# Attention scores as float32 products on 32-row strips, with twelve experts held in SBUF, in a two-layer attention and MoE kernel

### What does this kernel compute?

```python
x = x + attn_a(layernorm(x))    # 16 heads of 16, RoPE, causal softmax over 1024 keys
x = x + moe(layernorm(x))       # 16 experts, top 2, capacity 128, inner width 176, and a shared expert of 352
x = x + attn_b(layernorm(x))    # the same shapes, another RoPE table and other weights
x = x + moe(layernorm(x))       # the same expert weights again

# attention, for each head:
scores = q @ k.T / sqrt(16); scores = where(causal, scores, -inf)
out    = softmax(scores) @ v            # then all heads @ Wo
# moe, for each expert e on the tokens sent to it:
expert_out = (silu(buf @ w_gate[e]) * (buf @ w_up[e])) @ w_down[e]
```

### What was edited?

Scores are now float32 products of 16 rows (17 in pass 2, the last one being the shift), each head of a group on its own 32 rows of the array. Splits, stacks and their copies go; q and k are padded to 32 values a head, transposed four heads at a time (eight transposes a tile), and copied by ACT. A pass 1 unit covers all keys of a tile, up to 1024, over two PSUM banks, with one maximum; two such spans alternate. Pass 2 uses three single banks and ACT takes one head's 512 columns at a time. The shift is one DMA of the negated maxima. Twelve experts have space of their own and are loaded once, at the start; four are loaded into the arena after the last group of each layer. The q and k projection has one PSUM bank instead of two.

```diff
-TILE_UNITS = [[] for _ in range(NT)]
...
-        if keys > HALF:
-            TILE_UNITS[t].append((j, t, 0, HALF, False))
-            TILE_UNITS[t].append((j, t, HALF, keys - HALF, True))
...
+TILE_UNITS = [[(j, t, (t + 1) * P) for j in (2, 3, 0, 1)] for t in range(NT)]
...
+        def expert(e):
+            return kept[:, e, :] if e < KEPT else lent[:, e - KEPT, :]
...
+        def pass1_span(n):
+
+            first = 2 * (n % 2)
+            return banks[:, first:first + 2, :].rearrange("p b n -> p (b n)")
...
         def pass2_bank(use):
-            return 3 + 2 * (use % 2)
+            return 4 + use % 3
...
+            for e in range(KEPT):
+                load_expert(e)
...
-                    for part in range(PARTS):
-                        sp.dma_start(qk_st[SR + part:SR + part + 1, g, 0], shift[:, part, :]).then_inc(shift_loaded, 16)
-                    if g > 0:
-                        load_experts(l, g - 1)
...
+                    sp.wait_ge(s2_read, turn_of(l, g) + 1)
+                    sp.dma_start(qT[HD:P:ROWS, g, :], negmax[:, :]).then_inc(shift_loaded, 16)
+
+                sp.wait_ge(pv_done, (l + 1) * NG * NS)
+                for e in range(KEPT, E):
+                    load_expert(e)
...
+            def copy_qk(l, t):
+                i = l * NT + t
+                act.wait_ge(qT_done, i + 1)
+                nc.scalar.copy(qT[:, :, t * P:(t + 1) * P], bank(6).rearrange("p (g s) -> p g s", g=NG)).then_inc(qT_read, 1)
+                act.wait_ge(kT_done, i + 1)
+                nc.scalar.copy(kT[:, :, t * P:(t + 1) * P], bank(7).rearrange("p (g s) -> p g s", g=NG)).then_inc(kT_read, 1)
...
-                for pair in range(2):
-                    u = use_of(l, g, s, pair)
+                for j in range(GH):
+                    u = use_of(l, g, s, j)
                     act.wait_ge(s2_done, u + 1)
-                    nc.scalar.activation(probs(n, pair)[:, :, 0:width], banks[:, pass2_bank(u):pass2_bank(u) + 2, 0:width],
+                    nc.scalar.activation(probs(n, j // 2)[:, j % 2, 0:width], bank(pass2_bank(u))[:, 0:width],
                                          ACT.Exp, scale=HD ** -0.5).then_inc(s2_read, 1)
...
-                if on_diagonal:
-                    nc.vector.tensor_tensor_reduce(
-                        out=dump[:, n % 2, 0:width], in0=scores, in1=mask[:, HALF - width:HALF], scale=1.0, scalar=NEG,
-                        op0=ALU.add, op1=ALU.max, accum_out=rowmax[:, m, j, t:t + 1]).then_inc(s1_read, 1)
-                else:
-                    nc.vector.tensor_reduce(out=rowmax_a[:, m, j, t - NT // 2:t - NT // 2 + 1], in_=scores,
-                                            axis=AX.X, op=ALU.max).then_inc(s1_read, 1)
...
+                nc.vector.tensor_tensor_reduce(
+                    out=dump[:, n % 2, 0:width], in0=pass1_span(n)[:, 0:width], in1=mask[:, S - width:S], scale=1.0, scalar=NEG,
+                    op0=ALU.add, op1=ALU.max, accum_out=rowmax[:, m, j, t:t + 1]).then_inc(s1_read, 1)
...
             def pass1_unit(l, g, n, unit):
...
+                rows = head_rows(j, HD)
...
+                if n >= 2:
+
+                    pe.wait_ge(s1_read, n - 1)
+                span = pass1_span(n)
+                for first in range(0, width, HALF):
+                    end = min(first + HALF, width)
+                    last = nc.tensor.matmul(span[:, first:end], qT[rows, g, t * P:(t + 1) * P], kT[rows, g, first:end],
+                                            start=True, stop=True)
+                last.then_inc(s1_done, 1)
...
+            def pass2(l, g, s, j):
...
+                rows = head_rows(j, HD + 1)
+                if u >= 3:
+
+                    pe.wait_ge(s2_read, u - 2)
+                nc.tensor.matmul(bank(pass2_bank(u))[:, 0:width], kT[rows, g, kt * P:(kt + 1) * P],
+                                 qT[rows, g, q0:q0 + width], start=True, stop=True).then_inc(s2_done, 1)
```

More of the change, by code:

```diff
@@ L44 @@
 NG = NH // GH
[L45 to L48, removed]
+ROWS = 32
 VW = 32
@@ L62 @@
 EXPERT_WORDS = KT * 2 * I + 2 * H
-GROUP_WORDS = GH * S
-FREED = [min(E, (g + 1) * GROUP_WORDS // EXPERT_WORDS) for g in range(NG - 1)] + [E]
+KEPT = 12
 STEPS = [(0, 0), (0, 1), (0, 2), (0, 3), (1, 0), (1, 4), (1, 5), (1, 6), (1, 7), (1, 1), (1, 2), (1, 3)]
@@ L116 @@
 WORK = np.cumsum([0] + [columns(x)[1] + STEP_FIXED for x in STEPS])
-KEYS = np.cumsum([0] + [u[3] + UNIT_FIXED for u in ALL_UNITS] * (NG - 1))
-EARLY = 18
+KEYS = np.cumsum([0] + [u[2] + UNIT_FIXED for u in ALL_UNITS] * (NG - 1))
+EARLY = 12
 EARLIEST = 2
@@ L164, in build, with wgu_of, wd_of @@
         oT = norms[:, :].rearrange("p (g s) -> p g s", g=NG)
[L166 to L169, removed]
-        GUW = KT * 2 * I
[L171 to L175, removed]
+        QW = NG * S
+        arena = sb("arena", [P, 2 * QW])
+        qT = arena[:, 0:QW].rearrange("p (g s) -> p g s", g=NG)
+        kT = arena[:, QW:2 * QW].rearrange("p (g s) -> p g s", g=NG)
+        hsT = arena[:, 0:3 * S].rearrange("p (m s) -> p m s", m=3)
+        v_x = sb("v_x", [P, NT, NH, VW])
+        GUW = KT * 2 * I
+        kept = sb("kept", [P, KEPT, EXPERT_WORDS])
+        lent = arena[:, 3 * S:3 * S + (E - KEPT) * EXPERT_WORDS].rearrange("p (e w) -> p e w", e=E - KEPT)
+        def expert(e):
+            return kept[:, e, :] if e < KEPT else lent[:, e - KEPT, :]
+        def wgu_of(e):
+            return expert(e)[:, 0:GUW].rearrange("p (k n) -> p k n", k=KT)
+        def wd_of(e):
+            return expert(e)[0:IH, GUW:EXPERT_WORDS].rearrange("p (k n) -> p k n", k=2)
+        stage = sb("stage", [P, 8 * 2 * H])
         rope_a = [stage[:, 1024 * b:1024 * b + 512] for b in range(2)]
         rope_b = [stage[:, 1024 * b + 512:1024 * b + 1024] for b in range(2)]
-        roped = [stage[:, 2048 + 512 * b:2560 + 512 * b] for b in range(3)]
+        roped = [stage[:, 2048 + 1024 * b:3072 + 1024 * b].rearrange("p (h w) -> p h w", w=ROWS) for b in range(2)]
         silu_s = [stage[:, 512 * b:512 * b + 512] for b in range(2)]
         eo = [stage[:, 1024 + 256 * b:1280 + 256 * b] for b in range(4)]
-        parts_all = sb("parts_all", [P, 3 * NH * NB * HD])
-        parts = parts_all[:, :].bitcast(BF16).rearrange("p (b h j d) -> p b h j d", b=3, h=2 * NH, j=NB)
-        hsT = parts_all[:, 0:3 * S].rearrange("p (m s) -> p m s", m=3)
         probs_all = sb("probs", [P, 8, HALF])
@@ L210, in build @@
         rstd = sb("rstd", [P, NT])
-        dump = sb("dump", [P, 2, HALF], BF16)
+        dump = sb("dump", [P, 2, S], BF16)
         rowmax = sb("rowmax", [P, 2, GH, NT])
-        rowmax_a = sb("rowmax_a", [P, 2, GH, NT // 2])
         negmax = sb("negmax", [GH * NT, P])
-        negrest = sb("negrest", [GH * NT, P])
-        shift = sb("shift", [GH * NT, PARTS, P], BF16)
         recip = sb("recip", [P, 2, NH])
@@ L318, in build @@
         rope_sum = sem("rope_sum")
[L319 to L324, removed]
+        pads_ready = sem("pads_ready")
+        qT_done = sem("qT_done")
+        kT_done = sem("kT_done")
+        qT_read = sem("qT_read")
+        kT_read = sem("kT_read")
         v_copied = sem("v_copied")
@@ L398, in _, with load_expert @@
                              zeros).then_inc(slots_zeroed, 16)
[L400 to L405, removed]
+            def load_expert(e):
+                sp.dma_start(wgu_of(e), wgu[e].rearrange("(k p) n -> p k n", p=P)).then_inc(expert_loaded[e], 16)
+                sp.dma_start(wd_of(e), wdown[e].rearrange("(k p) n -> p k n", p=IH)).then_inc(expert_loaded[e], 16)
+            for e in range(KEPT):
+                load_expert(e)
             for l in range(LAYERS):
[L409 to L412, removed]
                 for g in range(NG):
-                    for part in range(PARTS):
[L415 to L419, removed]
-                        sp.dma_start(qk_st[SR + part:SR + part + 1, g, 0], shift[:, part, :]).then_inc(shift_loaded, 16)
-                    if g > 0:
-                        load_experts(l, g - 1)
-                load_experts(l, NG - 1)
+                    sp.wait_ge(s2_read, turn_of(l, g) + 1)
[3 more added lines that the diff above has]
+                    load_expert(e)
                 if l + 1 < LAYERS:
@@ L467, in _, with finish_pads @@
                                     base=0, pattern=[[1, P]], channel_multiplier=-1).then_inc(consts_ready, 1)
-            nc.gpsimd.affine_select(out=mask[:, HALF - P:HALF], in_=mask[:, HALF - P:HALF],
+            nc.gpsimd.affine_select(out=mask[:, S - P:S], in_=mask[:, S - P:S],
                                     compare_op=ALU.is_ge, fill=NEG, base=0, pattern=[[-1, P]],
                                     channel_multiplier=1).then_inc(mask_ready, 1)
+            for b in range(2):
+                nc.gpsimd.memset(roped[b][:, :, HD:ROWS], 0.0).then_inc(pads_ready, 1)
+            def finish_pads():
+                pool.wait_ge(pads_ready, 2)
+                for b in range(2):
```

(167 more changed lines are left out.)

105 lines of the change are left out of this document (22 added, 83 removed).

### Where does the old version spend its time?

One profiled execution on the slowest core, in us unless ns is written; L12 is line 12 of the kernel. 1 busy time (PEld: TensorE's weight loads), 2 busy tenths in 40 slices (PEclk: granted clock), 3 DMA queues, 4 the chain that ended last, 5 costly groups with the idle time before them and its releaser, 6 DMA issues.

```text
span 629.6 us, 9903 instructions
## 1 busy us (share of the span) xinstructions
PE 525.2 (83%) x3169; PEld 275.9 (44%) x3169; DVE 348.5 (55%) x1040; ACT 305.0 (48%) x510; POOL 199.2 (32%) x348
## 2 busy tenths in 40 slices
PE   7787899999989997995557878999999999979920
PEld 5555233333227645773235542333332384557710
DVE  4687988878206732221667879878770185212223
ACT  3788256666783310341146781766668632113300
POOL 4644022222332263002775430313132141700044
PEclk9899779989999999998788995899999999979975
DMA  9200000303046224112210000003033170241134
GB/s 305 72 2 2 3 0 3 104 3 104 4 138 190 68 77 159 58 52 76 65 33 18 2 1 2 2 3 104 4 104 110 36 203 12 104 145 50 52 102 131
DMA packets 36113, 42.53 MB, mean 68 GB/s; under 512 B 5638, under 2 KB 33145, under 8 KB 36064
## 3 DMA queue, kind: packets, MB, share of 16 engines
q1 hardware_dynamic: 32720, 33.22, 17.2%
q0 software_dynamic: 3072, 8.16, 4.1%
q10 hardware_dynamic: 272, 0.52, 0.2%
HBM read 30.20 MB, written 11.53 MB: 66 GB/s over the span
## 4 chain that ended last, share of the span: by engine, by line
PE 57%; POOL 11%; issue 10%; DVE 10%; ACT 7%; DMA 4%; SPq 0%; POOLq 0%; ACTq 0%; DVEq 0%
PE banks L978 10%; PE banks L938 10%; PE banks L962 9%; PE banks L1203 7%; POOL probs L500 5%; PE banks L1221 4%; ACT probs L595 4%; POOL slots_dram L556 3%; PE banks L989 3%; PE banks L1058 2%; PE banks L1153 2%; PE banks L1027 2%; DVE stage L843 1%; DVE dump L742 1%; PE banks L999 1%
## 5 line engine op out<-in xcount | busy, mean ns | idle before, releaser
L742 DVE CUSTOM_DVE_ANT_0 dump<-banks,mask 128x128 bf16<-128x128 f32 (+3 forms) x256 | 118.4, 485 | 23.8 <-PE banks L938 22.8
L938 PE MATMUL banks<-arena 96*128 96x512 bf16 (+3 forms) x384 | 115.4, 353 | 15.6 <-DVE rowmax_a L746 9.0
L595 ACT ACTIVATE probs<-banks 128x1024 f32<-128x1024 f32 (+3 forms) x128 | 100.8, 841 | 46.5 <-PE banks L962 45.7
L962 PE MATMUL banks<-arena 99*128 99x512 bf16 (+3 forms) x384 | 96.1, 341 | 5.6 <-ACT probs L595 4.2
L746 DVE TENSOR_REDUCE rowmax_a<-banks 128x1 f32<-128x512 f32 x128 | 88.1, 688 | 16.4 <-PE banks L938 15.9
L938 PEld LDWEIGHTS banks<-arena 96*128 96x128 bf16 x384 | 37.5, 100 | 73.6 <-issue 51.4
L500 POOL DMA_INDIRECT probs<-eo_dram,get_at x32 | 32.0, 999 | 110.8 <-DMA eo_dram<-stage 102.3
L487 POOL TENSOR_SCALAR_AFFINE_SELECT probs<-probs 128x256 f32<-128x256 f32 x80 | 32.3, 409 | 101.1 <-ACT probs L595 100.5
L962 PEld LDWEIGHTS banks<-arena 99*128 99x128 bf16 x384 | 28.4, 100 | 77.2 <-ACT probs L595 47.6
L978 PE MATMUL banks<-probs,arena 128*32 128x512 f32 (+3 forms) x512 | 56.7, 515 | 0.3 <-ACT norms L601 0.3
L595 ACT ACTIVATE stage<-banks 128x1024 f32<-128x1024 f32 (+2 forms) x64 | 45.3, 762 | 15.1 <-PE banks L962 15.0
(11 more groups left out here) (113 smaller groups left out, 754.7 us busy)
## 6 DMA issues: line engine op xcount, KB each, us to landing
arena<-wgu_dram SPq DMA_DIRECT2D x32, 352.0 KB
arena<-wdown_dram SPq DMA_DIRECT2D x32, 176.0 KB
probs<-slots_dram SPq DMA_DIRECT2D x8, 512.0 KB, 5.4
eo_dram<-stage SPq DMA_DIRECT2D x32, 128.0 KB, 1.7
slots_dram<-o_tok SPq DMA_DIRECT2D x8, 256.0 KB, 6.2
x_sb<-x_dram SPq DMA_DIRECT2D x8, 128.0 KB, 4.6
out_dram<-x_sb SPq DMA_DIRECT2D x8, 128.0 KB, 1.9
wsgu_sb<-wsgu_dram SPq DMA_DIRECT2D x1, 704.0 KB, 6.1
```

Source lines behind the costliest of these rows:

```text
L595: nc.scalar.activation(probs(n, pair)[:, :, 0:width], banks[:, pass2_bank(u):pass2_bank(u) + 2, 0:width], ACT.Exp, scale=HD ** -0.5).then_ ...
L742: nc.vector.tensor_tensor_reduce(out=dump[:, n % 2, 0:width], in0=scores, in1=mask[:, HALF - width:HALF], scale=1.0, scalar=NEG, op0=ALU.a ...
L938: nc.tensor.matmul(bank(b)[:, 0:width], heads(0, g * GH + j)[0:SR, t * P:(t + 1) * P], heads(1, g * GH + j)[0:SR, first:first + width], st ...
L962: last = nc.tensor.matmul(bank(pass2_bank(u) + j)[:, 0:width], heads(1, h)[0:SA, kt * P:(kt + 1) * P], heads(0, h)[0:SA, q0:q0 + width], s ...
```

### How long did it take before?

| | before |
|---|---|
| median of 3 runs | 630.5 us |
| span of the profiled execution | 629.6 us |
| PE busy | 525.2 us (83%) |
| DVE busy | 348.5 us (55%) |
| ACT busy | 305.0 us (48%) |
| maxima on DVE, L742 and L746, busy | 118.4 and 88.1 us |
| exponentials on ACT, L595, busy | 100.8 and 45.3 us |
| chain: PE L978, L938, L962 | 10%, 10%, 9% of the span |
| DVE and ACT busy in 30 to 60 us (front, layer 0) | 25.12 and 26.32 of 30 us |
| DVE and ACT busy in 120 to 150 us (both passes, layer 0) | 23.47 and 19.46 of 30 us |
| first and last shift of a group (L611 starts) | 73.9 and 470.9 us |

### What did the forecast say?

PE's queue, DVE's maxima and ACT's exponentials were taken to pace each other in woven groups. From 630.5 us, 18 off for front and shift, plus 30 for strips and 9 for ACT gave 651; likeliest 644, range 608 to 684.

### What happened to the run time?

Run time went up by 70.7%.

The changed kernel takes 1074.45 us (four runs, 1072.76 to 1077.12) against 630.76 us: a ratio of 1.707, 95% interval 1.700 to 1.713. It was forecast slower, at 644 us with 684 as the upper end; the loss is over thirty times what was forecast.

The account below looks back on a forecast made before the run.

Parts of the forecast that it names:

- the shift: Shift DMA, which stood on the chain for 3.38 us: 3 us a layer expected to come off.
- The overlap of the strips: Score products in woven groups: row strips overlap, but two queue per 1024-key unit; 5 us a woven group, 30 us added.
- The front: Before attention: removing splits, stacks and their copies was to take 6 us off each layer.
- ACT's second fixed part: Exponentials: ACT pays its fixed part twice as often, about 0.24 us each; 4.5 us a layer in last groups, 9 in all.
- DVE's saving: DVE loses some 12 us of front work a layer and saves about 0.15 us for each second maximum.
- the rival way on which DVE alone paces the woven groups: Strips overlap fully, woven groups take 28 us, front gives 12 us a layer: near 606 us; chance of faster 0.31.
- The resident experts: Expert loads: keeping experts resident saves only transfers that nothing waited for; no term in the sum.

### Why was the prediction wrong?

The direction was right, but the sum behind it left out the main cause, so that is in good part luck. The size missed by a factor of thirty, by two steps.

- **The main cause, left out of the prediction.** It took every price from rows at 2.4 GHz and said nothing of TensorE's clock. Score products on 16 or 17 rows ran at 1.2 GHz: granted clock 0.50 from 58 to 417 us and again from about 600 to 950, with PE busy for 340 of 359 us in the first. The price of that: in the kernel with 32-row products, the same five steps took 39.7 us at 0.50 and 22.6 us at 1.00. Scaling the 709 us of these two stretches by 0.57 gives 404, so some 305 of the 444 us lost are the clock. That is an estimate from five steps; no run held 16-row strips at full clock throughout.
- **Why the clock was low.** The rows that a product engages were one cause, shown by two pairs of kernels that differ in nothing else. Zero rows added to fill the strips to 32 let the clock rise in layer 1 for two stretches of some 22 and 27 us. With eight full-array bf16 products added at each step under both, 32 rows instead of 16 took the clock of one window from 0.52 to 0.70. More work on the full array raised it too: 24 added products a step instead of eight took it to 0.82. The type was not the cause. Float32 scores over 128 rows without strips ran at 1.00, and the kernel took 923.1 us, 151 us less than with strips; bf16 scores on 16-row strips stayed at 0.50. Rows are not the whole of it: in the kernel before, 96-row score products, ahead of the first products with V, ran at 0.50 from 70 to 86 us, with PE recorded as busy for 14.62 of 16 us and DVE for 14.70. How much of the low clock on strips comes from waits is open. The Trainium skill, "TensorE: Matmul & The Clock Gate", Part 1, says that the clock is gated by how busy TensorE has been. By the busy time of the profile, which counts a product from issue to end, this doesn't hold here: with PE busy for 29.12 of 30 us the trace has 0.50, and the measurement decides.
- **The overlap of the strips, which the prediction took too high.** It wrote "I expect the row strips to overlap as well", by the example of the products with V, which are on column strips, and priced the shortfall at 5 us for each woven group (one in which both passes run), 30 in all. At full clock such a group would take about 90.3 x 0.57 = 51 us, an estimate: 20 more than the 31 of before, four times the 5. Six of them are 120 of the some 140 us that the clock leaves unexplained. Strips do run side by side: three heads' products of 384 columns took 1.66 us, one alone 1.64. But pass 2 has three PSUM banks for four heads, so the fourth waits for an exponential and then runs alone: 3.9 us for four heads at the low clock, in a group without maxima. In pass 1 a unit of 1024 keys is two products on one strip, 3.41 us in the chain at the low clock. The Trainium skill, "TensorE: Matmul & The Clock Gate", Part 3, gives a speedup of 3.07 for four 32-row products at once. Here the estimated 51 us of a group are only 1.45 times better than the 74.3 us measured with the scores on all 128 rows and no strips. The Trainium skill, "TensorEngine Tiling (Array Packing)", "Gotcha 1: PSUM Pressure", says that different row tiles cannot access the same PSUM bank at once. No run here tries that: the fourth product waits because its bank still holds scores that ACT has to read.
- **The front.** It was to give 6 us a layer, and the shift 3. The first shift (the negated maxima of the first group of heads) came at 81.2 us instead of 73.9, 7 us later. With bf16 on the strips it came at 59.7 us, 14 us earlier than before, so the removed splits, the copies and the single maximum for each unit gave more than the 6. The float32 products, and the clock that is low from 58 us on, took that back.
- **ACT's second fixed part and DVE's saving.** Two exponentials of 512 columns take 2 x 596 = 1192 ns where one of 1024 took 1023, so the second fixed part is 0.17 us; 0.24 was taken. A maximum of 1024 columns takes 1.22 us, and 0.08 to read the result, as the 1.3 that was taken. Neither engine limits any more: in 240 to 270 us they are busy for 8.4 and 8.3 of 30. So the 9 us for ACT, and the rival way on which DVE alone paces the woven groups, had nothing to act on.
- **The resident experts** changed nothing that shows: 23.71 MB are read instead of 30.20, and the part from the last product with V to the end takes 127 us against 129.

Put together, a woven group went from 31 to about 51 us (the estimate above) by float32 products that overlap little, and from 51 to 90 by the clock. With bf16 on the same strips a woven group took 45.7 us and the kernel 716.2 us even at the low clock, so float32 makes up about half of such a group.

### What carries over to other kernels?

Before products are moved to fewer rows of the array, price them at half the clock as well, and read the granted clock beside the busy share: here PE was busy for 90% of the span, and for 709 us of the span its clock was at 1.2 GHz. Don't count on strips to pay for float32 unless the banks and the order let as many strips run at once as there are heads: one bank too few already left the fourth alone, and in bf16 on the same strips a woven group took 45.7 us instead of 90.3. When a kernel on strips is slow, the same order over all rows is a cheap comparison: it was 151 us faster.

### What did the runs show of the hardware that was not expected?

- The granted clock fell though TensorE was recorded as busy for 27.61 of 28 us: it was 0.50 over the 359 us after them. The kernel before had 16 us of this in each layer, on 96 rows.
- Rows of zeros count: 32 rows instead of 16 or 17, with nothing added to the sums, raised the clock in one window from 0.52 to 0.70 (both with eight added products) and saved 160 us.
- With 32 rows, the same code ran in one execution at both levels, 39.7 and 22.6 us for the same steps.
- A record of the products with V, 512 columns on all rows, took 605 ns before and 1062 ns in the low stretches: work that was not changed paid too.

It stays open how rows, the number of strips at work and the waits between products together set the clock. Four strips kept full at once weren't tried.
